# Moving the work at the two edges of the expert stages, and 16-bit comparison flags in the router

## The chip, the cores and the metric

The kernel runs on one core of one Trainium2 chip. The metric is the device time in microseconds (us) of one execution, median of several; a lower number is better.

## The reference

`x` has 4 batches of 512 tokens with 128 features. Six stages follow one another, each on a layer norm of the running `x`, each with a residual:

```python
x = x + 0.5 * ffn0(layernorm(x))   # 8 experts + 1 shared, top-2 router
x = x + attention(layernorm(x))    # 16 heads, latent q/k, rotary part
x = x + 0.5 * ffn0(layernorm(x))
x = x + 0.5 * tree(layernorm(x))   # 8 trees, depth 7
x = x + mixture(layernorm(x))      # 9 shifted gated products, a layer norm of its own
x = x + 0.5 * tree(layernorm(x))
...
# ffn0: every expert is silu(x @ w1) * (x @ w3) @ w2, times the router's weight
scores = softmax(x @ router_w)
sel = top_k(scores + expert_bias, 2)    # the weight is the score, without the bias
# tree: silu(x @ W_in.T + b_in), masked to the path that the signs of the logits take, @ W_out.T
```

## The kernel before

The six stages are called moe0, attn, moe1, tree0, mix and tree1 (`p` = 0 to 5). Each walks over the batches (`b` = 0 to 3), and every matrix is feature-major: 128 features on the partitions, 512 tokens in a row. A matrix product in full precision is three products of a high and a low part (`three`, L1416 to L1418). So each hidden tile is split: ScalarE copies out the high part (`hidden_high`, `nodes_high`, L620), GpSimd subtracts to get the low part (`hidden_low`, L511; in a tree L610), and TensorE multiplies high, high and low by the down weights (`down_mm`, L1531, L1532, L1534; in a tree `tree_out`, L1547, L1548, L1553).

There is no scheduler: every engine runs its own instruction list, written out by hand, strictly in order, and waits on semaphores. Where a line stands in an engine's list decides what waits behind it.

An expert stage takes nine experts `i` = 0 to 8 a batch, numbered `j` = 9b + i, so the last two of a stage are j = 34 and 35. For each, TensorE makes the gate and up products, ScalarE the silu (L728), VectorE two products (L1183 with the router's weight, L1187 the hidden tile). `down_mm` follows three experts behind. The sum over the nine stays in one bank; ScalarE copies it out (`tail_copy`, the copy `yT<-bank`, L620), TensorE transposes it to token-major (`tail_T`, L1411 on `yT`), VectorE adds it to `X` (`tail_add`, L982).

The norm of a finished batch is a chain over all engines: VectorE `statistics` (L948) and `aggregate` (L959 to L963), GpSimd `rstd_of` (L471) and `shift_of` (L476), ScalarE `normalised` (four ACTIVATEs, L627), TensorE `xn_T` (L1411 on `xn`), ScalarE `x_high` (copy `xhi<-bank`), VectorE `x_low` (L975). Each stage begins on batch 0 while the norm of batches 2 and 3 is still going on.

The router (`router_1`, `router_2`, L1039 to L1070) runs on VectorE, once a batch, eight times in all. Its third part makes two 128x256 flag tiles in `rcmp` (L1061 greater, L1062 equal), multiplies one by a constant triangle `before` (L1064), adds them (L1065) and counts (L1067).

In attention a batch has eight head pairs `pr`. TensorE makes the scores (L1665) in two parts, ScalarE exponentiates each (L791, part 0 1.02 us, part 1 1.45 us), VectorE clips (L1218, L1219), TensorE multiplies by the values (L1685). The queries and keys of the next batch are prepared in between (`prepare`, `queries_high`, `roped` L1094, `rotated` L495, `rot_high`, `rotated_low` L501).

In a tree stage, per tree `t`: TensorE `count` (L1815) and `logits` of the next tree, ScalarE two silus (`leaf_or_node`, L851), VectorE `decide` (L1285) and two masks (L1331), ScalarE `nodes_high`, GpSimd two low parts, TensorE `tree_out` two trees behind. The tree's input weights `tin` come in four pieces (ScalarE `weights_high`, GpSimd `weights_low` L489); piece k serves trees 2k and 2k + 1.

## Time and profile before

| | us |
|---|---|
| median of 3 runs | 613.63 (613.18 to 613.65) |
| the profiled execution | 608.82 |
| its span, first to last instruction | 607.0 |
| TensorE busy in it | 570.7 |
| mean granted clock in it | 0.969 |

A profile is one execution. A granted clock of 1.00 is 2.4 GHz on TensorE, 0.50 is 1.2 GHz. A releaser is what a wait ended on; idle time of an engine that is not the bottleneck costs nothing. The first seam (moe0 to attn) lies at 107 to 131 us, the second (moe1 to tree0) at 333 to 353 us.

### The profile page before, as it was taken

How to read it: one execution, taken by the hardware profiler on the slowest of the kernel's cores; microseconds unless marked ns; L12 is line 12 of the kernel's file. 1: busy time of each engine (PE TensorE's matmuls, PEld its weight loads, DVE VectorE, ACT ScalarE, POOL GpSimd, SP SyncE). 2: the span in 40 equal slices, each digit the busy share in tenths (PEclk: the TensorE clock that was granted, in tenths of full speed). 3: DMA queues.
4: the chain of work that ended last, by engine and by line, in shares of the span. 5: the costliest groups of instructions: out<-in, count | busy, mean ns of one | idle time of the engine just before them, and what ended most of it. 6: DMA issues, size and time to landing. Idle time of an engine off the chain costs nothing.

```text
span 607.0 us, 9856 instructions
## 1 busy us (share of the span) xinstructions
PE 570.7 (94%) x3076; PEld 416.6 (69%) x3076; DVE 462.1 (76%) x990; ACT 446.4 (74%) x750; POOL 335.4 (55%) x296
## 2 busy tenths in 40 slices
PE   7889999899999999989999899999999989999997
PEld 4668787554555454767788577777787776777775
DVE  5978886586879879498887687787847768877675
ACT  3577766668878878478767787878866659887774
POOL 3354566510002000176767798889854446988885
PEclk8899999858999989999999999999999999999999
DMA  7413324554555510604512000000000000000000
GB/s 253 151 42 115 140 71 163 131 144 103 122 146 132 144 32 2 252 3 138 195 48 108 1 2 0 2 1 2 2 0 2 1 1 2 0 2 18 18 18 18
DMA packets 22052, 41.32 MB, mean 68 GB/s; under 512 B 3184, under 2 KB 7920, under 8 KB 21168
## 3 DMA queue, kind: packets, MB, share of 16 engines
q1 hardware_dynamic: 22000, 40.69, 22.6%
q8 instruction: 25, 0.41, 0.3%
q14 instruction: 27, 0.22, 0.1%
HBM read 33.21 MB, written 7.47 MB: 67 GB/s over the span
## 4 chain that ended last, share of the span: by engine, by line
PE 59%; issue 12%; POOL 11%; ACT 10%; DVE 8%; POOLq 0%; DVEq 0%; ACTq 0%
PE bank L1416 8%; PE bank L1418 7%; PE bank L1417 7%; PE bank L1685 7%; POOL QS L610 5%; PE bank L1665 5%; PE bank L1411 5%; POOL up_lo L610 3%; PE bank L1547 3%; PE bank L1553 3%; PE bank L1548 3%; ACT xn L627 2%; PE bank L1531 2%; PE bank L1534 2%; ACT work L791 2%
## 5 line engine op out<-in xcount | busy, mean ns | idle before, releaser
L511 POOL TENSOR_TENSOR QS<-work,KS 128x512 fp32r<-128x512 f32 x72 | 93.0, 1293 | 108.8 <-ACT KS L620 107.2
L610 POOL TENSOR_TENSOR QS<-work,KS 128x512 fp32r<-128x512 f32 x86 | 110.9, 1314 | 25.4 <-ACT KS L620 25.0
L620 ACT ACTIVATE KS<-work 128x512 fp32r<-128x512 f32 x160 | 96.1, 629 | 25.6 <-DVE work L1187 25.4
L851 ACT ACTIVATE work<-bank,tb_s 128x512 f32<-128x512 f32 x128 | 81.4, 688 | 29.9 <-PE bank L1418 28.0
L1331 DVE SCALAR_TENSOR_TENSOR work<-bank,limit_s,work 128x512 f32<-128x512 f32 x128 | 89.7, 742 | 2.5 <-ACT work L851 1.1
L791 ACT ACTIVATE work<-bank 128x1024 f32<-128x1024 f32 x64 | 77.6, 1246 | 15.1 <-PE bank L1685 11.1
L1285 DVE TENSOR_SCALAR dec<-bank,tb_s 128x512 bf16<-128x512 f32 x64 | 48.0, 749 | 40.6 <-PE bank L1418 40.0
L1416 PE MATMUL bank<-xhi,tin_s 128*128 128x512 f32 x128 | 62.3, 486 | 0.0
L1416 PE MATMUL bank<-xhi,up_hi 128*128 128x512 f32 x144 | 61.3, 425 | 0.9 <-DVE work L1183 0.6
L1218 DVE SCALAR_TENSOR_TENSOR work<-work,caps_s 128x256 f32<-128x256 f32 x64 | 44.9, 701 | 21.0 <-ACT work L791 20.2
L1417 PE MATMUL bank<-xlo,up_hi 128*128 128x512 f32 x144 | 57.8, 401 | 0.0
L1418 PE MATMUL bank<-xhi,up_lo 128*128 128x512 f32 x144 | 57.6, 400 | 0.0
L471 POOL TENSOR_TENSOR rstd<-veps,mhalf 128x4 f32<-128x4 f32 x24 | 26.8, 1116 | 52.7 <-DVE veps L963 52.7
L610 POOL TENSOR_TENSOR up_lo<-work,up_hi 128x512 fp32r<-128x512 f32 x40 | 51.1, 1301 | 5.8 <-ACT up_hi L620 5.6
L1187 DVE TENSOR_TENSOR work<-work,bank 128x512 f32<-128x512 f32 x72 | 49.4, 686 | 6.5 <-ACT work L728 1.9
L1418 PE MATMUL bank<-xhi,tin_s 128*128 128x512 f32 x128 | 50.5, 395 | 0.0
L1417 PE MATMUL bank<-xlo,tin_s 128*128 128x512 f32 x128 | 50.1, 392 | 0.0
L1665 PE MATMUL bank<-QS,KS 36*128 36x256 f32 (+3 forms) x256 | 44.8, 413 | 4.8 <-ACT work L791 3.7
L1685 PE MATMUL bank<-work,v_aug 128*32 128x256 f32 (+3 forms) x512 | 47.0, 467 | 1.3 <-ACT avT L620 1.3
L1665 PEld LDWEIGHTS bank<-QS,KS 36*128 36x128 f32 x256 | 27.3, 204 | 28.2 <-issue 14.3
L1183 DVE TENSOR_TENSOR work<-bank,tin_s 128x512 f32<-128x512 f32 x62 | 42.5, 685 | 5.1 <-DMA tin_s<-g_rows 2.0
L728 ACT ACTIVATE bank<-bank 128x512 f32<-128x512 f32 x64 | 37.4, 584 | 10.8 <-PE bank L1418 10.3
(168 smaller groups left out, 1335.6 us busy)
## 6 DMA issues: line engine op xcount, KB each, us to landing
tin_s<-g_rows SPq DMA_DIRECT2D x31, 512.0 KB, 5.8
QS<-q_rows SPq DMA_DIRECT2D x24, 96.0 KB
KS<-k_rows SPq DMA_DIRECT2D x24, 96.0 KB
q_rows<-mix_w SPq DMA_DIRECT2D x8, 256.0 KB, 2.5
k_rows<-mix_w SPq DMA_DIRECT2D x8, 256.0 KB, 2.2
QS<-q_rows SPq DMA_DIRECT2D x8, 192.0 KB
KS<-k_rows SPq DMA_DIRECT2D x8, 192.0 KB
X<-in_x SPq DMA_DIRECT2D x4, 256.0 KB, 6.2
```

What stands on the lines that cost most here:

```text
L511: nc.gpsimd.tensor_tensor(node_lo[j % LAG], h_s[:, j % 4, :], node_hi[j % LAG].bitcast(F32), ALU.subtract).then_inc(s["h_lo"], 1)
L610: nc.gpsimd.tensor_tensor(node_lo[j % NODES], h_s[:, j % 4, :], node_hi[j % NODES].bitcast(F32), ALU.subtract).then_inc(s["h_lo"], 1)
L620: return nc.scalar.activation(dst, src, ACT.Copy, **kw)
L791: nc.scalar.activation(pb[:, pr % 4, banks.start * L:banks.stop * L], bank[:, banks, :].rearrange("p a l -> p (a l)"), ACT.Exp, scale=QK_S ...
L851: nc.scalar.activation(act_s[:, j % 4, :], bank[:, j % 4, :], ACT.Silu, bias=tb[:, i:i + 1]).then_inc(s["silu"], 1)
L1187: V.tensor_tensor(h_s[:, j % 4, :], a, g_ps if i else u_ps, ALU.mult).then_inc(s["h"], 1)
L1331: V.scalar_tensor_tensor(h_s[:, j % 4, :], bank[:, 6 + t % 2, :], limit[:, c:c + 1], act_s[:, j % 4, :], ALU.is_lt, ALU.mult).then_inc(s[" ...
L1416: mm(dst, whi, hi, start=True, stop=False)
L1417: mm(dst, whi, lo, start=False, stop=False)
L1418: return mm(dst, wlo, hi, start=False, stop=True)
L1665: ins = mm(dst, KS[r, pr, kt * P:(kt + 1) * P], QS[r, pr, kt * P:L], start=True, stop=True)
L1685: ins = mm(bank[32 * q:32 * q + 32, psR, kt * P:L], v_aug[:, kt, 4 * g + q, :], src, start=(kt == 0), stop=(kt == 2))
```

## The change

Three things are changed; `n0` is 4(p + 1).

1. End of both expert stages. On VectorE the statistics of batch 2, its aggregation and, in moe0, the two rotary products are issued behind the hidden products of experts 34 and 35 instead of ahead of them. On GpSimd rstd and shift follow the last low part. In moe0 ScalarE issues the load of the exponential's table (the one-element `warm` activation) before the last high copy; before, it stood behind the norm of batch 2.
2. Start of attention and of tree0. The norm of batch 2 (`normalised`, `xn_T`, `x_high`, `x_low`) is taken out of the handover and put into the new stage: in attention at pairs 0 to 3, in tree0 at trees 0 to 2. The copy of the last expert sum follows the first exponential or the first silus. In tree0 the last piece of `tin` is split at trees 1 and 2 instead of ahead of the stage, and the chain of the next norm in batch 0 is one tree later.
3. Router. `rcmp` and a copy of the triangle (`before_f`, made once) are 16-bit floats.

```diff
@@ -217,7 +217,9 @@
         rt = sb("rt", [P, 8, TT, NE])
-        rcmp = sb("rcmp", [P, 2, TT, NE, NE])
...
+        rcmp = sb("rcmp", [P, 2, TT, NE, NE], BF16)
+        before_f = sb("before_f", [P, NE, NE], BF16)
         rsum = sb("rsum", [P, 4, TT])
@@ -517,9 +519,6 @@
                                 shift_of(n0 + b - 2)
-                            if last and i == 8:
-                                rstd_of(n0 + b - 1)
-                                shift_of(n0 + b - 1)
                             if first and p == 0 and i == 6:
@@ -540,11 +539,11 @@
                     over_batches(p, body)
+                    rstd_of(n0 + NB - 2)
+                    shift_of(n0 + NB - 2)
                     if p == 0:
...
                         rotated_low(1)
-                    else:
-                        weights_low("tin", 3)
                 elif ph == "attn":
@@ -597,10 +596,12 @@
                                         mixture_rstd(NB - 1)
-                                elif t == (2 if final else 4) and (not final or b == 1):
+                                elif t == (2 if final else 4 if b else 5) and (not final or b == 1):
                                     n = n0 - 1 if final else n0 + b - 1
...
                                     shift_of(n)
+                                if not final and b == 0 and t == 2:
+                                    weights_low("tin", 3)
                                 if final and last and t == TREES - 1:
@@ -770,10 +771,10 @@
                     over_batches(p, body)
+                    if ahead:
...
+                        nc.scalar.activation(warm[:], mhalf[:, 0:1], ACT.Exp)
                     hidden_high(NB - 1, NX - 1)
-                    normalised(n0 + NB - 2, NB - 2)
-                    if p > 0:
-                        weights_high("tin", 3)
                 elif ph == "attn":
@@ -796,8 +797,7 @@
-                                x_high(n0 - 2, NB - 2, psR)
+                                tail_copy(p, 0)
                                 rot_high(1)
@@ -808,6 +808,11 @@
+                            if first and pr == 0:
+                                normalised(n0 - 2, NB - 2)
+                            if first and pr == 2:
+                                x_high(n0 - 2, NB - 2, psH)
                             if pr in (4, 6) or pr in (0, 2) and not first:
@@ -830,8 +835,6 @@
                                 weights_T(S["moe1"], 0, psT)
-                    nc.scalar.activation(warm[:], mhalf[:, 0:1], ACT.Exp)
-                    tail_copy(p, 0)
                     more = p < n_phases - 1
@@ -861,23 +864,24 @@
                         if first:
-                            if not late:
-                                tail_copy(p, b)
                             leaf_or_node(0, 0)
-                            if late:
-                                tail_copy(p, b)
+                            tail_copy(p, b)
                         for t in range(TREES):
...
                                 tail_copy(p, b)
-                            if t == 6 and not final:
+                            if t == (7 if first else 6) and not final:
                                 normalised(n0 + b - 1, before_of(b))
...
                             nodes_high(b, t)
-                            if first and not final and t == 0:
...
-                                x_high(n0 - 2, NB - 2)
+                            if first and not final:
...
+                                if t == 0:
+                                    normalised(n0 - 2, NB - 2)
+                                if t == 1:
+                                    x_high(n0 - 2, NB - 2)
+                                    weights_high("tin", 3)
                             if late and t == 2:
@@ -888,7 +892,7 @@
                                 x_high(n0 - 1, NB - 1)
-                            if t == 6 and not final:
+                            if t == (7 if first else 6) and not final:
                                 x_high(n0 + b - 1, before_of(b))
@@ -1061,7 +1065,7 @@
                 elif part == 2:
-                    step(V.tensor_tensor(rcmp[:, 1], rcmp[:, 1], before[:].unsqueeze(1).to_broadcast([P, TT, NE, NE]), ALU.mult))
+                    step(V.tensor_tensor(rcmp[:, 1], rcmp[:, 1], before_f[:].unsqueeze(1).to_broadcast([P, TT, NE, NE]), ALU.mult))
                     step(V.tensor_tensor(rcmp[:, 0], rcmp[:, 0], rcmp[:, 1], ALU.add))
@@ -1153,11 +1157,6 @@
                                     tail_add(p, b, False)
-                                if last and i == 7:
-                                    wait_apart(dve, x_new, chain - NB + 2)
-                                    statistics(chain + 1, before_of(b))
-                                if last and i == 8:
-                                    aggregate(chain + 1)
                             if ahead:
@@ -1167,8 +1166,6 @@
                                     keys_low(0, psT)
-                                if last and i in (7, 8):
-                                    roped(1, i - 7, (psR, psT)[i - 7])
                             j = NX * b + i
@@ -1185,6 +1182,13 @@
                             V.tensor_tensor(h_s[:, j % 4, :], a, g_ps if i else u_ps, ALU.mult).then_inc(s["h"], 1)
+                            if last and i == 7:
+                                wait_apart(dve, x_new, chain - NB + 2)
+                                statistics(chain + 1, before_of(b))
+                            if last and i == 8:
+                                aggregate(chain + 1)
+                            if ahead and last and i in (7, 8):
+                                roped(1, i - 7, (psR, psT)[i - 7])
@@ -1202,6 +1206,8 @@
                         dve.wait_ge(setup_p, 4)
+                        V.tensor_copy(before_f[:], before[:]).then_inc(setup_v, 1)
+                        dve.wait_ge(setup_v, 2)
                         for part in range(4):
@@ -1233,9 +1239,9 @@
                                 aggregate(n0 + b - 2)
+                            if first and pr == 3:
+                                x_low(n0 - 2, NB - 2, psH)
                             clip(b, pr, 0)
-                            if first and pr == 0:
-                                x_low(n0 - 2, NB - 2, psR)
                             if pr == 1 and not last:
@@ -1308,11 +1314,12 @@
                                     tail_add(p, 0, False)
-                                if not (final and b == 1) and t == 3:
+                                d = int(first)
+                                if not (final and b == 1) and t == 3 + d:
                                     tail_add(p, b, False)
-                                if not final and t == 4:
+                                if not final and t == 4 + d:
                                     statistics(n, xb)
-                                if not final and t == 5:
+                                if not final and t == 5 + d:
                                     aggregate(n)
@@ -1330,7 +1337,7 @@
                                                        act_s[:, j % 4, :], ALU.is_lt, ALU.mult).then_inc(s["mask"], 1)
-                            if t == (5 if late else 1) and first:
+                            if t == (5 if late else 2) and first:
                                 x_low(n0 - 2, NB - 2)
@@ -1338,8 +1345,10 @@
                                 tail_add(p, b, False)
-                            if not final and t == 7:
+                            if not final and not first and t == 7:
                                 x_low(n, xb)
+                            if not final and b == 1 and t == 0:
+                                x_low(n0 - 1, NB - 1)
                     over_batches(p, body)
@@ -1734,7 +1743,11 @@
                             if pr == 0 and first:
-                                tail_T(p, b, True, psR)
+                                shared(x_new, n0 - NB, psR)
+                                tail_T(p, b, False, psR)
+                            if pr == 2 and first:
+                                shared(x_lo_ready, n0 - 1, psH)
+                                xn_T(n0 - 2, psH)
                             if pr == 5 and first:
@@ -1775,8 +1788,6 @@
                     down_mm(p - 1, NX * NB - 1)
-                    shared(x_lo_ready, n0 - 1, psR)
-                    xn_T(n0 - 2, psR)
                     pe.wait_ge(y_sb, ysb)
@@ -1830,15 +1841,15 @@
-                            if first and t == (4 if final else 0):
+                            if first and t == (4 if final else 1):
                                 xn_T(n0 - 2)
-                            if t == (7 if final and b == 1 else 2):
+                            if t == (7 if final and b == 1 else 3 if first and not final else 2):
                                 if final and b:
...
                                 xn_T(n0 - 1)
-                            if t == 6 and not final:
+                            if t == (6 if b else 7) and not final:
                                 xn_T(n0 + b - 1)
```

## Rows read from the trace of the kernel before

**Rows 1.** The page: busy time of each engine over the span.

```profile
PE 570.7 (94%) x3076; PEld 416.6 (69%) x3076; DVE 462.1 (76%) x990; ACT 446.4 (74%) x750; POOL 335.4 (55%) x296
```

**Rows 2.** Windows: stretch, length, busy engines, granted clock (PEclk), DMA share, GB/s.

```profile
117.00:140.00 23.00, 21.75 (x99) 12.94 (x97) 14.33 (x33) 16.00 (x19) 3.27 (x3) 0.50 0.58 148
...
335.00:347.00 12.00, 9.41 (x40) 6.04 (x39) 6.84 (x16) 8.36 (x18) 7.97 (x8) 1.00 0.00 1
...
222.00:226.00 4.00, 4.00 (x20) 1.55 (x18) 1.15 (x3) 2.83 (x4) 0.00 (x0) 0.57 0.00 0
```

**Rows 3.** Timeline (start, length, us), first seam, VectorE.

```profile
111.17 0.37 DVE L959 BATCH_NORM_AGGREGATE mv<-stats 128x2 f32<-128x6 f32 x4
...
112.32 0.68 DVE L1183 TENSOR_TENSOR work<-bank,tin_s 128x512 f32<-128x512 f32 x1
```

**Rows 4.** Timeline, first seam, GpSimd and ScalarE.

```profile
113.22 1.02 POOL L471 TENSOR_TENSOR rstd<-veps,mhalf 128x4 f32<-128x4 f32 x1
...
114.47 1.27 POOL L511 TENSOR_TENSOR QS<-work,KS 128x512 fp32r<-128x512 f32 x1
115.71 1.28 POOL L495 TENSOR_TENSOR lgT<-ck_x,lgT 128x512 f32<-128x512 f32 x1
...
114.56 1.65 ACT L627 ACTIVATE xn<-X,shift,rstd 128x128 f32<-128x128 f32 x4 [0.18 <-POOL shift L476]
116.23 1.28 ACT L833 ACT_TABLE_LOAD   x1
...
117.63 0.58 ACT L620 ACTIVATE yT<-bank 128x512 f32<-128x512 f32 x1
...
120.01 1.46 ACT L791 ACTIVATE work<-bank 128x1536 f32<-128x1536 f32 x1
```

**Rows 5.** Timeline, first seam, TensorE.

```profile
115.80 0.49 PE L1534 MATMUL bank<-QS,down_hi 128*128 128x512 f32 x1 [0.64 <-POOL QS L511]
...
118.26 1.71 PE L1665 MATMUL bank<-QS,KS 36*128 36x256 f32 x8 [0.91 <-ACT yT L620]
...
121.35 1.05 PE L1411 MATMUL bank<-ident_s,yT 128*128 128x128 f32 x4
...
130.51 1.21 PE L1665 MATMUL bank<-QS,KS 36*128 36x256 f32 x6
```

**Rows 6.** Timeline, second seam, VectorE, GpSimd and ScalarE.

```profile
335.89 0.37 DVE L959 BATCH_NORM_AGGREGATE mv<-stats 128x2 f32<-128x6 f32 x4
...
336.44 0.69 DVE L1183 TENSOR_TENSOR work<-bank,tin_s 128x512 f32<-128x512 f32 x1
...
337.95 1.01 POOL L471 TENSOR_TENSOR rstd<-veps,mhalf 128x4 f32<-128x4 f32 x1
...
339.19 1.30 POOL L489 TENSOR_TENSOR tin_s<-work,tin_s 128x512 fp32r<-128x512 f32 x1
...
343.12 2.42 ACT L851 ACTIVATE work<-bank,tb_s 128x512 f32<-128x512 f32 x4
345.40 1.17 ACT L620 ACTIVATE KS<-work 128x512 fp32r<-128x512 f32 x2
```

**Rows 7.** Timeline, second seam, TensorE.

```profile
341.76 0.50 PE L1534 MATMUL bank<-QS,down_hi 128*128 128x512 f32 x1 [1.32 <-POOL QS L511]
...
346.54 0.39 PE L1815 MATMUL bank<-dec,path_s 128*128 128x512 bf16 x1 [0.45 <-DVE dec L1285]
...
349.95 0.38 PE L1815 MATMUL bank<-dec,path_s 128*128 128x512 bf16 x1
```

**Rows 8.** The comparison tile: ns min/median/max, first and last start, form.

```profile
L1064 DVE TENSOR_TENSOR rcmp<-rcmp,before_s x8: 406/964/992, 14.2 to 306.3; 128x256 f32<-128x256 f32 x8
L1065 DVE TENSOR_TENSOR rcmp<-rcmp x8: 424/425/1394, 14.7 to 307.4; 128x256 f32<-128x256 f32 x8
```

**Rows 9.** Timeline, attention, TensorE: the scores, part 1, pair 0, batches 1, 2.

```profile
151.56 0.82 PE L1665 MATMUL bank<-QS,KS 36*128 36x256 f32 x6
...
180.86 0.82 PE L1665 MATMUL bank<-QS,KS 36*128 36x256 f32 x6
```

## The prediction

> **What bounds the kernel now.** I read the page first. TensorE is busy in 94% of the span, the next engine in 76% [rows 1], so the time goes where TensorE waits or runs slowly. The chain of waits leaves TensorE only at the stage edges, in the first batches of the expert stages, in attention and in the last stages. The change touches the first two of these. The windows then show what the edges cost [rows 2]. Around the second seam TensorE is busy 9.41 of 12.0 us, at the full clock. After the first it looks busy (21.75 of 23.0 us), but at a granted clock of 0.50, that is 1.2 GHz; it fell while TensorE waited at the handover. A busy row at 0.50 is not a good one: four transposes take 1.05 us there [rows 5]. Last I read both seams engine by engine, and ask for each moved line what waits behind it.
>
> **First seam, the handover.** On VectorE the aggregation starts at 111.17 and the last expert's first product at 112.32 [rows 3]: aggregation and rotary product put 1.15 us ahead of h(35). Issued behind it, they make h(35) some 1.1 us earlier. (The statistics and the other rotary product, in front of expert 34, only pass behind h(34): they still stand ahead of 35.) ScalarE's high part moves along. On GpSimd rstd and shift took 113.22 to 114.47 [rows 4]; they filled a gap in which it waited for that high part, so their leaving frees nothing here, and the low part moves by the same 1.1 us, from 114.47 to 113.4. TensorE's last down product goes from 115.80 [rows 5] to 114.7. Behind it stands the copy of the sum, yT. Before, ScalarE first normalised (1.65 us from 114.56), loaded the table (1.28 us) and copied at 117.63 [rows 4]. Now the table is loaded ahead of h(35), where ScalarE waits anyway for some 2 us: cost nothing; without that cover, 1.3. The norm is gone from here, so the copy starts when the sum is there, at 115.5, and TensorE's scores at 116.2 instead of 118.26 [rows 5]: 2.1 us gained.
>
> **What is late next.** The second part of the first exponential stands behind `rot_high`, which waits for GpSimd. There rstd and shift now run behind the low part: 113.4 + 1.27 + 1.25, then the rotation 1.28 [rows 4], is 117.2. ScalarE's copy (0.6) ends at 117.85, so this exponential moves from 120.01 [rows 4] to 117.9: again 2.1. The norm (1.65) comes behind it; TensorE has the values of batch 0 to make meanwhile, 12 small products, 2.6 us at half clock, so it is covered; without that cover it costs its 1.65. But the transposes of xn, which ran while TensorE waited for ScalarE, now stand in pair 2 between two score parts. At half clock that is 0.85 us of TensorE's own time, as for the four of yT [rows 5]. The scores of pair 3, before at 130.51 [rows 5], come at 129.2: of 2.1 us, 1.3 are left. The queue of SP is passed by no wait; its copies of pairs 4 to 7 wait for the last down product and start 1.1 us earlier. I take -1.3, ends 0 and -2.1.
>
> The clock is not improved by this. The pause between the last down products and the first scores is shorter at its end, but TensorE does less in it (the transposes have left). I take the same 23 us at 0.50.
>
> **Second seam, the handover.** On VectorE the aggregation costs 0.55 us ahead of expert 35 (335.89 to 336.44) [rows 6]. On GpSimd, which is the bottleneck here, the list was low part 34, rstd and shift (337.95 to 339.19), `tin` piece 2 (1.30), low part 35. rstd and shift, 1.24, leave, and the start is 0.55 earlier; so the last down product goes from 341.76 [rows 7] to 340.0: 1.75 gained. The last `tin` piece (1.3 on GpSimd, 0.6 on ScalarE) serves trees 6 and 7; at tree 2 it is in time, and costs nothing.
>
> **What takes its place.** In tree 1 TensorE now stands at the transposes of xn, and behind them are count and logits of all later trees. After 340.0 it has a count, a pair of logits, a count and a pair: 14 products. A product of 512 columns takes 0.23 us (346.54 to 349.95 holds 13 of them and four transposes, 0.44 [rows 7]). With two short waits for decision and silus it is free at 343.95. ScalarE: the logits of tree 1 are there at 342.2, two silus (2.42 for four [rows 6]) waiting also for the decision end at 343.45, two high copies (1.17 [rows 6]; the masks are there in time) at 344.6, the norm (1.65 as in [rows 4]) at 346.25. So TensorE waits 2.3 us. Its transposes take 0.44, and the count of tree 2 starts at 346.75 instead of 346.54 [rows 7]. Everything gained is spent: the old order had the norm done during the wait for the sum and paid in two small pauses, the new one pays in one. ScalarE is then behind by three copies, but the high parts of trees 1 and 2 come just ahead of `tree_out`, which is two trees later. I take +0.2, with ends -1.0 (silus and copies closer together) and +1.0 (ScalarE's lag reaches `tree_out`). The later norm of batch 0 (one tree on) and its `x_low` in batch 1 have some 6 us until TensorE asks: nothing.
>
> **Router.** L1064 and L1065 become all 16-bit. Undisturbed they take 406 and 424 ns for 256 elements, disturbed by GpSimd up to 992 and 1394 [rows 8]. Each may save between nothing and half of its 0.42; a good part is fixed, so I take 0.12. The comparisons still read 32-bit scores, and the count reads one element after the other: nothing. Of eight rounds only two stand where VectorE is the bound, the second of moe0 and the first of moe1: -0.3 with what the first brings forward, ends 0 and -1.5, since a shorter L1064 may let L1065 start before GpSimd and escape its 1 us. The copy into `before_f`, some 0.2, is made while TensorE has four products at half clock: nothing.
>
> The Trainium skill, VectorE: DVE Perf Modes, "The perf-mode tier table", has 16-bit `tensor_tensor` in SBUF at two elements a cycle and `tensor_reduce` at one; 128 cycles saved at its 0.96 GHz is an estimate of 0.13 us each, by which the sum stays the same.
>
> **Sum.** -1.3 + 0.2 - 0.3 = -1.4. The profiled execution takes 608.82, which would become 607.4 (span 605.6). The median lies 4.81 above it, in things the profile doesn't show; I take the difference over: 613.63 - 1.4 = 612.2.
>
> **Rivals.** (a) The clock at the first seam comes back earlier or never falls. Batch 0 of attention takes 33.3 us (118.26 to 151.56) and the next, with more in it, 29.3 [rows 5, 9], so 4 us hang on it. For: it isn't tied to this pause alone; at 222 it fell with TensorE busy all the time, and was back within 4 us, at a mean of 0.57 [rows 2]. Against: still a pause with little in it. Taking 3 of the 4: 609.2.
> (b) The first seam brings nothing. With norm, `x_high` and `rot_high` between its exponentials (1.65 + 0.6 + 0.6), ScalarE rather than TensorE sets pairs 1 to 3, and eats the 1.3. For: ScalarE has no spare time at the start of the new pairs. Against: at half clock TensorE is the slower. 613.5.
> (c) Slower: the clock falls in the second seam, at 346, behind the 2.3 us wait. There TensorE has no idle time, so each us at 1.2 GHz costs 0.5. It cancels the gain from a stretch of 2.8 us, and passes +0.2% from 5.3 us. One stretch as at 222 (a mean of 0.57 over 4 us is 3.4 us at 0.50 [rows 2]) costs 1.7: 613.9. Two such cost 3.4: 615.6. For: before, the clock fell at the other seam after a similar stretch. Against: here TensorE was idle 1.3 us before 341.76 [rows 7] and the clock held [rows 2].
> [...]
>
> **How the numbers follow.** "Faster" and "slower" are by over 0.2%, 1.2 us, about what a measurement of this kernel can tell from no change: below 612.4, above 614.9. Forecast 0.42 (612.2, spread 611 to 613.3 by its bounds: 0.27 faster, 0.15 same), (a) 0.22, (b) 0.14, (c) with one stretch 0.10, with two 0.12, in which I put all that delays the trees. Faster 0.50, same 0.38, slower 0.12. The range takes in (a) down to 609.0 and ends at 614.6, leaving out its lower end and the double (c).
>
> **What would show it.** After: the last down product at 114.7 and the first scores at 116.2; the exponential behind the rotation at 117.9; a clock of 0.50 for some 23 us; the scores of pair 3 at 129.2. Second seam: last down product 340.0 less what came before, then a gap of 2.3 us ahead of the transposes of xn, and the count of tree 2 at +0.2 against the seam's start. L1065 at 0.3 us. The prediction is wrong if the clock's stretch changes, if TensorE doesn't wait at the transposes in tree 1, or if ScalarE is busy through pairs 0 to 3.

## The result, and the profile after

| | before | after |
|---|---|---|
| median of the first 4 executions, us | 613.64 (613.18 to 614.43) | 605.64 (605.16 to 607.32) |
| ratio of these, 95% interval | | 0.9878 (0.9838 to 0.9918) |
| the profiled execution, us | 608.82 | 607.32 |
| its span and mean granted clock | 607.0, 0.969 | 605.5, 0.975 |
| all executions of the study: number, mean with standard error | 185, 612.93 ± 0.20 | 39, 608.53 ± 0.44 |
| their median, lowest and highest | 613.2, 607.4, 617.4 | 608.0, 604.7, 614.4 |

Forecast: 612.2 (609.0 to 614.6). Between the two traces the span falls by 1.5 us, just as forecast (605.6). That agreement is luck: the second trace also has 7 us less at 1.2 GHz (2 x span x (1 - clock), see below), which the forecast had left as it was. The measured 8.0 us contain something else, and the last two lines are the key: one execution of either kernel lies anywhere in a range of 10 us, so neither a single trace nor four executions stand for a kernel. (The 185 and the 39 are all executions of both in the experiments below, for the changed kernel with its first four; three of all that ran took 697 to 1358 us and are left out, and 11 slow ones, over 1.5% above the fastest of their kernel, are kept: without them before has 612.8, and the two kernels with attention's end filled 608.0 and 608.9 instead of 609.4 and 611.1.)

The page after, busy time and the clock in 40 slices:

```profile
PE 567.5 (94%) x3060; PEld 414.6 (68%) x3076; DVE 461.8 (76%) x991; ACT 446.0 (74%) x750; POOL 337.2 (56%) x296
...
PEclk8899999959999989999999999999999999999999
```

Windows of the changed kernel, to set against [rows 2] (columns as there):

```profile
117.00:140.00 23.00, 20.84 (x113) 11.90 (x111) 14.90 (x33) 16.86 (x23) 4.54 (x4) 0.63 0.58 152
335.00:347.00 12.00, 9.16 (x38) 6.43 (x39) 7.88 (x16) 8.97 (x18) 7.89 (x8) 1.00 0.00 1
220.00:224.00 4.00, 4.00 (x21) 1.81 (x20) 1.24 (x4) 2.97 (x4) 0.00 (x0) 0.61 0.00 0
```

The clock behind the first seam has a mean of 0.63 instead of 0.50. Here it fell at 121.9 and stayed down for 17 us; before, it fell at 116.4, for 24 us.

The first seam after, timeline of ScalarE, GpSimd and TensorE (start, length, us), against [rows 4, 5]. Its first line is the last up product, from which I measure:

```profile
110.33 0.39 PE L1427 MATMUL bank<-xhi,up_lo 128*128 128x512 f32 x1
...
111.32 1.28 ACT L776 ACT_TABLE_LOAD   x1
...
113.36 0.63 ACT L621 ACTIVATE KS<-work 128x512 fp32r<-128x512 f32 x1 [0.54 <-DVE work L1184]
...
114.07 1.29 POOL L513 TENSOR_TENSOR QS<-work,KS 128x512 fp32r<-128x512 f32 x1 [1.38 <-ACT KS L621]
...
115.42 0.50 PE L1543 MATMUL bank<-QS,down_hi 128*128 128x512 f32 x1
...
115.95 0.60 ACT L621 ACTIVATE yT<-bank 128x512 f32<-128x512 f32 x1
...
116.60 1.05 PE L1674 MATMUL bank<-QS,KS 36*128 36x256 f32 x8 [0.69 <-ACT yT L621]
...
116.78 1.28 POOL L497 TENSOR_TENSOR lgT<-ck_x,lgT 128x512 f32<-128x512 f32 x1
...
118.62 1.43 ACT L792 ACTIVATE work<-bank 128x1536 f32<-128x1536 f32 x1
...
128.82 1.21 PE L1674 MATMUL bank<-QS,KS 36*128 36x256 f32 x6
```

The same product before:

```profile
109.57 0.39 PE L1418 MATMUL bank<-xhi,up_lo 128*128 128x512 f32 x1
```

The start of moe0's last up product (expert 35) differs from trace to trace by up to 2 us in the unfilled kernels, in either order, so I compare distances from it. To the last down product: 5.09, before 6.23. To the scores: 6.27, before 8.69. To the exponential behind the rotation: 8.29, before 10.44. To the scores of pair 3: 18.49, before 20.94.

The second seam after, GpSimd, ScalarE and TensorE, against [rows 6, 7], again from the last up product on:

```profile
332.87 0.39 PE L1427 MATMUL bank<-xhi,up_lo 128*128 128x512 f32 x1
...
335.65 1.29 POOL L491 TENSOR_TENSOR tin_s<-work,tin_s 128x512 fp32r<-128x512 f32 x1
...
336.90 1.31 POOL L513 TENSOR_TENSOR QS<-work,KS 128x512 fp32r<-128x512 f32 x1
338.18 1.00 POOL L473 TENSOR_TENSOR rstd<-veps,mhalf 128x4 f32<-128x4 f32 x1
...
338.26 0.50 PE L1543 MATMUL bank<-QS,down_hi 128*128 128x512 f32 x1
...
342.62 1.64 ACT L628 ACTIVATE xn<-X,shift,rstd 128x128 f32<-128x128 f32 x4
...
344.31 0.66 PE L1420 MATMUL bank<-ident_s,xn 128*128 128x128 f32 x4 [2.01 <-ACT xn L628]
...
344.80 0.38 PE L1826 MATMUL bank<-dec,path_s 128*128 128x512 bf16 x1
...
347.79 0.39 PE L1826 MATMUL bank<-dec,path_s 128*128 128x512 bf16 x1
...
351.24 0.38 PE L1826 MATMUL bank<-dec,path_s 128*128 128x512 bf16 x1
```

Before, that product and the count of tree 4:

```profile
334.62 0.39 PE L1418 MATMUL bank<-xhi,up_lo 128*128 128x512 f32 x1
...
352.94 0.39 PE L1815 MATMUL bank<-dec,path_s 128*128 128x512 bf16 x1
```

From the up product the last down product comes after 5.39 us, before 7.14: 1.75 gained. The next line of TensorE with a long wait is that of xn in tree 1, for 2.01 us. The count of tree 2 comes 11.93 us after the up product, before 11.92, and that of tree 4 18.37, before 18.32.

The flags, ns min/median/max, against [rows 8]:

```profile
L1068 DVE TENSOR_TENSOR rcmp<-rcmp,before_f x8: 274/842/855, 15.4 to 304.6; 128x256 bf16<-128x256 bf16 x8
L1069 DVE TENSOR_TENSOR rcmp<-rcmp x8: 291/292/1269, 15.8 to 305.5; 128x256 bf16<-128x256 bf16 x8
```

### The profile page after: what moved, and what is told of

Read it like the earlier page. It is cut to its first block, busy times and chain, and to the rows that moved or that the text cites. A ratio compares the mean times of both kernels' runs of the same rounds, so it can differ in the third digit from the quotient of the medians.

```text
span 605.5 us, 9842 instructions
## 1 busy us (share of the span) xinstructions
PE 567.5 (94%) x3060; PEld 414.6 (68%) x3076; DVE 461.8 (76%) x991; ACT 446.0 (74%) x750; POOL 337.2 (56%) x296
## 4 chain that ended last, share of the span: by engine, by line
PE 52%; issue 16%; POOL 16%; ACT 10%; DVE 6%; POOLq 0%; DVEq 0%; ACTq 0%
PE bank L1425 7%; PE bank L1694 7%; POOL QS L611 6%; PE bank L1427 6%; PE bank L1426 6%; PE bank L1674 5%; PE bank L1420 4%; POOL QS L513 3%; POOL up_lo L611 3%; PE bank L1556 3%; PE bank L1562 3%; PE bank L1557 3%; ACT work L792 2%; ACT xn L628 2%; PE bank L1528 1%
```

## The experiments

**How a time is split.** Every execution comes with its span and its mean granted clock. The clock has two levels, so the time at 1.2 GHz is 2 x span x (1 - clock): 607.0 x 0.031 x 2 = 38 us in the first trace. In the 185 executions of before the span follows this time along a line, span = 592.2 + 0.412 x (time at 1.2 GHz), with a scatter of 1.0 us about it. (A us at 1.2 GHz costs less than the half us that a busy TensorE would lose.) So for each kernel the table gives its mean, its mean time at 1.2 GHz, what this makes by the slope against the 45.9 us of before ("clock"), and how far its executions lie off that line ("schedule"). Standard errors: 0.5 to 1.2 us in the mean (0.2 for before), some 0.3 in "schedule", 1.3 to 2.9 us in the time at 1.2 GHz (0.5 and 1.2 us for before and after). "Clock" and "schedule" are a bookkeeping by the line of before, not two measured causes.

| kernel | n | mean, us | at 1.2 GHz, us | clock | schedule |
|---|---|---|---|---|---|
| before | 185 | 612.93 | 45.9 | 0 | 0 |
| after | 39 | 608.53 | 36.8 | -3.7 | -0.7 |
| first seam alone | 12 | 610.56 | 40.0 | -2.4 | +0.1 |
| second seam alone | 12 | 612.57 | 43.9 | -0.8 | +0.5 |
| router alone | 12 | 612.13 | 42.6 | -1.3 | +0.5 |
| first seam, order of VectorE and GpSimd only | 12 | 613.01 | 42.8 | -1.3 | +1.4 |
| both seams | 12 | 609.99 | 39.4 | -2.7 | -0.3 |
| first seam and router | 12 | 609.21 | 39.5 | -2.6 | -1.1 |
| after, norm kept at the second seam | 12 | 609.48 | 39.3 | -2.7 | -0.8 |
| after, first pause +1.5 us | 12 | 613.33 | 45.0 | -0.4 | +0.8 |
| after, first pause +4.3 us | 12 | 617.31 | 51.7 | +2.4 | +2.0 |
| after, first seam filled | 12 | 608.94 | 33.4 | -5.1 | +1.1 |
| after, end of attention filled | 11 | 609.37 | 35.2 | -4.4 | +0.9 |
| after, both filled | 12 | 611.14 | 35.2 | -4.4 | +2.6 |
| before, first seam filled | 12 | 610.39 | 35.5 | -4.3 | +1.7 |

**Which part does it, and what is a typical execution of before?** First the kernel before, unchanged:

> The kernel before, unchanged, for a second trace. Its profiled execution took 608.82, its other executions 613.2 to 614.4, so the first trace may be of an untypical one. Theory A (what I carried over: the 4.8 us lie outside what the trace shows): 613.6, and the span minus the first trace's 607.0 is spread over no one place. Theory B (the 4.8 us are time at 1.2 GHz that the first trace happened not to have): a span near 612, a mean granted clock of 0.95 to 0.96 instead of 0.969, and one or two more stretches at 0.50, at the first seam or near 222.

A mean of 614.31 over twelve (609.1 to 617.4), and 613.35 over the 35 that ran between them. Windows of this trace, TensorE only (length, busy, clock), behind the first seam and in the last batch of attention:

```profile
132.00:140.00 8.00, 8.00 (x45) 0.50 0.48 149
140.00:148.00 8.00, 8.00 (x59) 0.74 0.30 67
212.00:220.00 8.00, 6.93 (x53) 0.79 0.43 83
220.00:228.00 8.00, 8.00 (x58) 0.66 0.00 0
```

The first trace had 23.9 us at 1.2 GHz behind the first seam and 3.4 in attention's last batch; this one has 27.3 and 10.2, and is 3.5 us longer. Theory B holds in the main: of the 4.8 us that I carried over, 3.4 are time at 1.2 GHz of which the first trace happened to have little (37.6 us instead of 45.9), 0.7 are the scatter about the line, and by 0.7 the first median lies above the mean of the 185.

The first seam alone:

```diff
-                            if last and i == 8:
+                            if last and i == 8 and not (p in (0,)):
                                 rstd_of(n0 + b - 1)
...
+                            if last and p in (0,):
...
+                                    aggregate(chain + 1)
...
+                            if first and pr == 0:
+                                normalised(n0 - 2, NB - 2)
```

> Only the first seam reordered (VectorE, GpSimd, table load, norm of batch 2 into pairs 0 to 3); second seam and router as before. Theory A (schedule alone, the two profiles): the stretch at 1.2 GHz begins 5.5 us later and the handover is 2.1 us shorter, about -1.3 to -2.5: 611 to 612.3. Theory B (all the unforeseen 6 us hang on the clock at the first seam): 606 to 608, with a mean clock of 0.975. Theory C (they come from the router or the second seam): 612.

610.56, 2.4 below before (± 0.6). It lies between A and B; by the split all of it is clock (± 0.3), although the handover is 2.4 us shorter in its trace too.

The second seam alone (the same with `p in (2,)` and the tree part of the diff):

```diff
+                                if t == 0:
+                                    normalised(n0 - 2, NB - 2)
+                                if t == 1:
+                                    x_high(n0 - 2, NB - 2)
+                                    weights_high("tin", 3)
```

> Only the second seam reordered (norm of batch 2 and the last input weights into trees 0 to 2). The two profiles give +0.05 for it (1.70 against 1.75 gained ahead of it). Theories A and B: 613.5 to 613.8. Theory C (the second seam has part of the unforeseen gain, since its pause no longer lets the clock fall in a typical execution): 608 to 611, and the clock of the run before shows a stretch at 0.50 near 345 that this one lacks.

612.57, 0.4 below (± 0.9): no gain to be seen. Theory C's 608 to 611 is not borne out.

The router alone:

```diff
-        rcmp = sb("rcmp", [P, 2, TT, NE, NE])
+        rcmp = sb("rcmp", [P, 2, TT, NE, NE], BF16)
+        before_f = sb("before_f", [P, NE, NE], BF16)
```

> Only the 16-bit flags and the 16-bit triangle. The marker ahead of the second seam came 1.75 us earlier after the whole change. Theory A: -0.3 (613.3), the rest of that is the first seam's. Theory C: the router carries 2 us or more of the gain, 611 or less: VectorE is ahead in the first batches of both expert stages, L1065 at some 0.3 us. Theory B is indifferent: 613.3.

612.13, 0.8 below (± 0.6). The two 16-bit operations take 274 and 291 ns here as in the changed kernel, as expected, and from moe1's first up product to its last it is 89.1 us, and 89.2 in the traces with 32 bits. What it may gain is again at 1.2 GHz, and not certain.

**Do the parts add up?**

> The changed kernel, unchanged, for twelve executions instead of four and a second trace. In the first set every execution splits into time lost at 1.2 GHz (half of the time spent there, from span and mean clock) and a rest that hardly moves: the 35 of before average 45.9 us at 1.2 GHz and a rest of 588.6, seam 1 alone 39.8 and 588.9, the router alone 42.7 and 589.0, seam 2 alone 43.8 and 588.9. Theory D (the whole gain is time at 1.2 GHz, and the parts add up): 45.9 - 6.1 - 3.2 - 2.1 = 34.5 us at 1.2 GHz, a rest of 589, 608 us. Theory E (together they do more, as the four executions say): 29 us at 1.2 GHz, 606. Theory A (schedule, clock the same for both kernels): 612.

609.43 (± 0.8), beside 612.84 for the 35 of before that ran between them: 3.4 less, not 8.0. Its trace has 20.5 us at 1.2 GHz behind the first seam, and 17.1 in attention's last batch, where the clock is down for all of the second window:

```profile
117.00:140.00 23.00, 22.12 (x110) 12.83 (x108) 15.27 (x33) 17.72 (x25) 3.24 (x3) 0.56 0.58 150
213.00:229.00 16.00, 16.00 (x84) 9.72 (x83) 6.79 (x17) 7.54 (x12) 0.00 (x0) 0.50 0.02 4
```

TensorE is busy for all 16 us of it, so no pause stands inside this stretch. One stands ahead of it: the clock fell at 212.2, 1.7 us behind a wait of 1.00 us for the exponential, which ended at 210.5.

> Both seams reordered, router in 32 bits. Theory D: 613.5 - 3 - 1 = 609.5, with 37.7 us at 1.2 GHz. Theory E, if the router's part only matters together with the seams: 609 or more, and the next run would be near 606; if it doesn't: 606.

> First seam reordered and 16-bit flags; second seam as before. The second seam itself never shows a clock below 1.00 in six traces, so it should bring only its schedule: Theory A and E: within 0.5 us of the changed kernel, 606. Theory D: 613.5 - 3 - 1.4 = 609.

609.99 (the edits `p in (0, 2)`, `rcmp` in 32 bits) and 609.21 (`p in (0,)`, 16 bits). The three parts alone sum to -2.4 - 0.4 - 0.8 = -3.6, the whole is -4.4 ± 0.5. Theory D holds within the errors (1.2 us in the sum): they add up, and the first seam has the largest part, -2.4 ± 0.6. The second seam between these kernels is worth -0.6 ± 1.1 (610.56 to 609.99) and -0.7 ± 0.9 (609.21 to 608.53).

Of the first seam only the order on VectorE and GpSimd:

```diff
+                    if p in (0,):
+                        rstd_of(n0 + NB - 2)
+                        shift_of(n0 + NB - 2)
```

> Of the first seam only the reorder on VectorE and GpSimd (statistics, aggregation and rotary products behind the hidden products; rstd and shift behind the last low part); norm of batch 2, table load and copy of the sum as before. By the schedule the last down product comes 0.4 to 1.1 us earlier, but the copy of the sum waits behind the norm, whose rstd is now 1.3 us later: +0.5 to +1.3 us at the scores. Theory A: 614 to 615. Theory D (the time at 1.2 GHz follows the length of this pause): longer pause, no less of it, 614 or more; if it is 611, the pause isn't what decides.

613.01, no gain: the last down product comes 1.1 us earlier (5.1 us after the up product instead of 6.2), but ScalarE's norm stands ahead of the copy of the sum and waits for the later rstd. TensorE, in the timeline:

```profile
114.39 0.46 PE L1545 MATMUL bank<-QS,down_hi 128*128 128x512 f32 x1
117.33 1.00 PE L1422 MATMUL bank<-ident_s,xn 128*128 128x128 f32 x4 [2.48 <-issue]
119.29 1.71 PE L1676 MATMUL bank<-QS,KS 36*128 36x256 f32 x8 [0.95 <-ACT yT L623]
```

The order on these two engines brings nothing without the norm's move on ScalarE. This run also speaks against a simple rule. From the last down product to the scores it takes 4.90 us (before 2.46), of which TensorE waits 3.4, and Theory D asked for 614 or more with no less time at 1.2 GHz than before. There are 42.8 ± 1.7 us of it, not more than the 45.9 of before.

**The scatter.**

> The changed kernel again, for a third trace and twelve more executions. Its first four executions gave 605.64 (8.0 below before), the next twelve a mean of 609.43 beside 612.84 for before (3.4 below). Theory S (the schedule brings 1.5 us, as three numbers of the traces say: first seam -1.5, second -0.1, router 0; the rest is the scatter of the time at 1.2 GHz, and four executions were too few): a mean near 610 to 611. Theory T (the time at 1.2 GHz is shorter for good, by some 5 to 8 us, after the first seam): a mean of 609 to 609.5 and some 39 us at 1.2 GHz beside 45 for before. If the mean is near 606, the first four were typical, and neither holds.

> As the run before it: theory S a mean of 610 to 611, theory T 609 to 609.5. It gives a fourth trace, in which the stretch at the first seam is 17 to 20.5 us by theory T (five traces with the short handover: 20.5, 17.1, 17.1, 17.1, 20.5; five with the long one: 23.9, 27.3, 17.1, 17.1, 23.9), and up to 27 by theory S.

> The kernel before again: a mean of 612.5 to 614.3 as in three sets. Its trace: at the first seam 17 to 27 us at 1.2 GHz; from the last up product of expert 35 to the first up product of moe1 137 to 140 us (theory S and T), against 133 to 139 in the changed kernel.

608.70 and 608.34 for the changed kernel, 611.02 for before (and 613.43 for the 33 between them). All four traces of the changed kernel together show behind the first seam 17.1, 20.5, 17.1 and 17.1 us at 1.2 GHz, the three of before 23.9, 27.3 and 23.9. Before lies under its expected 612.5 to 614.3, and from moe0's last up product to moe1's first its third trace has 135.8 us, not 137 to 140. Theory T holds even so: the gain of clock is lasting, 36.8 ± 1.2 us against 45.9 ± 0.5. The first four executions were also low by chance, with 28 to 30 us at 1.2 GHz: if I draw four of the 35 later ones and four of before at random, their medians lie 8.0 or more apart in some 5 of 100 draws, and 4.5 apart in the middle.

**Does the pause at the first seam set the clock?** ScalarE is held up ahead of the copy of the sum, in the changed kernel:

```diff
                             if first and pr == 0:
+                                for k in range(16):
+                                    nc.scalar.activation(pauses[:, k:k + 1], mhalf[:, 0:1], ACT.Exp)
                                 tail_copy(p, 0)
```

> The changed kernel with 16 activations of one element, 0.2 us each, ahead of ScalarE's copy of the sum at the first seam: the handover is lengthened by 3.0 us, more than the change takes out of it (2.1 to 2.4). Only the result of those 16 is unused; all else is computed. Theory S: 609.4 + 3.0 = 612.4, with the same 39 us at 1.2 GHz. Theory T (a longer handover makes the stretch longer): 612.4 + 2.5 = 615, with 44 us or more at 1.2 GHz.

Timeline, TensorE and ScalarE:

```profile
114.35 0.44 PE L1546 MATMUL bank<-QS,down_hi 128*128 128x512 f32 x1
117.01 1.40 PE L1677 MATMUL bank<-QS,KS 36*128 36x256 f32 x8 [2.23 <-ACT yT L622]
...
114.89 1.59 ACT L802 ACTIVATE pauses<-mhalf 128x1 f32<-128x1 f32 x16
```

The sixteen took 1.59 us, half of what I had expected: the distance from the last down product to the scores grows by 1.5 us, from 1.18 to 2.66 (before: 2.46, with a us of transposes in it). The time grows by 4.8 ± 0.8 us: 1.5 off the line, which is just the pause, and 3.4 in clock, from 36.8 to 45.0 us at 1.2 GHz. So with a pause as long as before, the time at 1.2 GHz is as long as before (45.9). Where it returns is another matter. The trace does not have it behind the seam, where the stretch is 17.1 us as in the changed kernel, but in attention's last batch, with 17.1 us (before: 3.4, 10.2 and 3.4). Its windows, TensorE only (length, busy, clock):

```profile
132.00:140.00 8.00, 7.76 (x58) 0.84 0.55 160
212.00:220.00 8.00, 8.00 (x52) 0.57 0.25 34
220.00:228.00 8.00, 8.00 (x36) 0.50 0.00 0
```

One trace can't tell whether that is chance. That a longer pause put into the changed kernel lengthens the stretch right behind it is seen in the next run alone.

With 48 of them:

> As the run with 16 activations, with 48: those 16 took 1.59 us, so 4.8 us here, and the first seam's pause, 1.18 us in the changed kernel from the start of the last down product to the scores and 2.66 us with the 16, becomes 5.8. With the 16 the mean rose from 608.5 to 613.3, the time at 1.2 GHz from 36.8 to 45.2 us. Theory T (the pause sets the time at 1.2 GHz step by step): 3.2 us more of pause, and as much again at 1.2 GHz as before: 613.3 + 3.2 + 4 = 620, over 52 us at 1.2 GHz. Theory U (it only matters whether the clock falls early in attention or late; 45 us is what the long pause costs, not more): 613.3 + 3.2 = 616.5, with 45 us.

Timeline, TensorE, and then a window of all engines (clock third from the right):

```profile
121.11 1.64 PE L1677 MATMUL bank<-QS,KS 36*128 36x256 f32 x8 [5.00 <-ACT yT L622]
```

```profile
116.00:148.00 32.00, 26.66 (x122) 15.80 (x121) 17.21 (x38) 24.56 (x75) 5.50 (x6) 0.53 0.50 126
```

5.50 us from the last down product to the scores, a mean of 617.31 ± 0.8, 51.7 us at 1.2 GHz (30.7 of them behind the seam). Neither theory holds as it stands: the time is nearer to U (616.5), the time at 1.2 GHz is T's (over 52). The first 1.5 us of pause cost 4.8 ± 0.8, the next 2.8 cost 4.0 ± 1.1; that the clock follows less steeply as the pause grows is within the errors.

All unfilled kernels, put in order by the distance from the last down product to the scores, say the same with one exception. At 1.18 us (after, first seam alone, both seams, first seam and router, norm kept) there are 36.8 to 40.0 us at 1.2 GHz. At 2.46 to 2.66 (before, second seam alone, router alone, first pause +1.5) there are 42.6 to 45.9, at 5.50 there are 51.7. The exception is the order of VectorE and GpSimd only, with 42.8 at 4.90.

**And the other way: no pause.** Products whose result nobody reads fill TensorE's waits at the seam, in both kernels:

```diff
+            def fill(bk, n):
+                for _ in range(n):
+                    mm(bank[:, bk, :], attw_hi[:, 4, :], xhi[:, 0:L], start=True, stop=True)
...
                 mm(bank[:, psO, :], down_lo[:, i, :], node_hi[j % LAG], start=False, stop=False)
+                if p == 0 and j >= NX * NB - 2:
+                    fill(2, 3)
                 pe.wait_ge(m["h_lo"], j + 1)
...
                     down_mm(p - 1, NX * NB - 1)
+                    fill(psH, 3)
```

> The changed kernel, and in the first seam TensorE makes products of 128x512 whose result nobody reads while it would wait: three between the second and third down product of experts 34 and 35, three behind the last, five behind the transposes of the sum (14 in all, 0.23 us each at the full clock, 3.2 us; about 2.5 us of it beside waits that are there, so +0.7 us by itself). In all ten traces TensorE runs at 1.2 GHz for 17 to 27 us from 116 to 122 us on, mean near 20, which costs half of that. Theory F (the pauses of the first seam make the clock fall): the stretch is gone or short, 20 us less at 1.2 GHz than the changed kernel's 37 to 40: 609.4 - 10 + 0.7 = 600. Theory G (the weak products of attention do it, with or without a pause): 609.4 + 0.7 = 610.

> The kernel before with the first seam filled: three products behind the second down product of experts 34 and 35 each, three behind the last, four behind the transposes of xn (13 in all, 3.0 us, some 2.6 beside waits). Its handover lasts 2.1 us longer than the changed kernel's. Theory F: the 24 us at 1.2 GHz go as well, 613.1 - 11 + 0.4 = 602.5, and what is left between it and the filled changed kernel (2 to 3 us) is the schedule alone. Theory G: 613.5. A third outcome, that filling keeps the clock in the changed kernel and not here, would say that the 2.1 us decide: then it stays near 613.

608.94 and 610.39. In before the filling takes 10.4 ± 2.0 us off the time at 1.2 GHz (45.9 to 35.5) and is 2.5 ± 0.8 us faster although it adds work; in the changed kernel it takes 3.4 ± 2.1 (36.8 to 33.4), which its own cost eats. So filling brings before as far down at 1.2 GHz as the change does, and gives it 2.5 of the 4.4 us. Theory F foretold 600 (602.5 for before), though, and this is far off: the clock falls all the same, only later. TensorE-only windows of the filled changed kernel:

```profile
116.00:124.00 8.00, 8.00 (x46) 1.00 0.61 143
124.00:132.00 8.00, 6.66 (x32) 0.61 0.69 181
132.00:140.00 8.00, 8.00 (x45) 0.50 0.40 125
```

It falls at 125.8 (in the other two kernels with this seam filled at 122.6 and 125.6) instead of 115.6 to 121.9, and stays down for 20.5 us. The first pairs of attention bring waits of their own (in the changed kernel 1.12, 0.37 and 0.54 us in pairs 0 to 2), and at 124 to 132 TensorE is idle for 1.3 of 8 us.

The last batch of attention, filled ahead of the router's and the values' products:

```diff
                                     shared(S["moe1"]["r_exp_in"], 1, psT)
+                                    fill(psT, 3)
                                     router_mm(
```

> The changed kernel, and in the last batch of attention three such products ahead of the router's first twelve (8 columns each, 0.11 us apart) and three ahead of the values' twelve: six in all, +1.4 us by themselves where TensorE has no pause. In the ten traces the clock falls 215 to 222 us in, while TensorE is busy all the time, for 3.4 us (four traces) to 17 us (two). Theory F2 (it falls because these twelve and twelve products keep TensorE busy with little in it): the stretch shrinks, by up to 10 us on average: 609.4 - 5 + 1.4 = 606. Theory G2 (whatever comes in attention, it falls): 611.

> Both fillings. If F and F2 hold: 600 - 3.6 = 597, with some 10 us at 1.2 GHz left, all in the first 30 us. If only F holds: 602. If neither: 611.5.

609.37 ± 1.2 and 611.14 ± 1.1. In the trace of the first there is no time at 1.2 GHz in that batch, the only one of all without; but its mean time at 1.2 GHz, 35.2 ± 2.8, can't be told from 36.8. Inconclusive on F2, and no gain. With both filled it is 2.6 ± 1.2 us slower than the changed kernel (0.4 without its four slowest executions), so there is no gain either.

**The second seam: could the 2 us wait be saved?** The norm stays ahead of tree0, the rest of the change is kept:

```diff
                     hidden_high(NB - 1, NX - 1)
+                    if p > 0:
+                        normalised(n0 + NB - 2, NB - 2)
+                        weights_high("tin", 3)
```

> The changed kernel, but in the second seam the norm of batch 2 and the last input weights stay where they were before (ahead of tree0); only the order on VectorE and GpSimd is changed there. The 2.0 us wait of TensorE at the transposes of xn in tree 1 goes; instead the copy of the sum stands behind the norm. From the last up product of expert 35 to the count of tree 4 both kernels take 18.3 to 18.4 us. I expect 17.3 to 18.8 here, and a time within 0.8 us of the changed kernel's 608.5, if the second seam only moves a wait; 606.5 or less would say that moving the norm there cost what the reorder brought.

609.48 ± 0.65, 0.95 ± 0.8 above the changed kernel and so no saving. The trace has a surprise (TensorE in the timeline, then a window of all engines, clock third from the right):

```profile
341.29 0.66 PE L1429 MATMUL bank<-ident_s,xn 128*128 128x128 f32 x4 [0.81 <-ACT xn L631]
...
343.44 0.58 PE L1434 MATMUL bank<-xhi,tin_s 128*128 128x512 f32 x1 [1.27 <-ACT work L859]
343.81 0.63 PE L1435 MATMUL bank<-xlo,tin_s 128*128 128x512 f32 x1
```

```profile
343.00:347.00 4.00, 3.56 (x9) 2.50 (x10) 3.51 (x6) 3.87 (x8) 1.97 (x3) 0.59 0.00 0
```

Two shorter waits, 0.81 and 1.27 us, take the place of one of 2.01, and behind them the clock falls for 3.4 us: products of 0.43 us each instead of 0.23. It brings the count of tree 4 to 19.97 us after the up product, outside the 17.3 to 18.8 that I expected.

That is my rival (c), but this one trace does not tie it to the norm's place. The kernel with both fillings has the second seam of the changed kernel, with its one wait of 2.01 us, and there the clock fell at 344.5, also for 3.4 us (all engines, clock third from the right):

```profile
343.00:349.00 6.00, 5.19 (x19) 4.04 (x19) 2.92 (x5) 5.63 (x12) 4.80 (x5) 0.72 0.00 0
```

Its count of tree 4 comes at 19.94. In the ten other traces with that seam, the four of the changed kernel among them, the clock holds.

## Why the prediction was wrong

**The seams' schedule: the marks right, the sum not.** The last down product at the first seam came 1.14 us earlier (forecast 1.1), the scores 2.4 (2.1), the exponential behind the rotation 2.15 (2.1), the table load cost nothing. The scores of pair 3 came 2.45 earlier, not 1.3, so this term was too small. The xn transposes do stand in pair 2 and take 1.11 us, but the stretch from the first scores to pair 3 is 12.2 us in both traces: the first scores and products now run at the full clock (1.05 us for the eight scores instead of 1.71). Even where the clock fell at the same point as before (the second trace of the changed kernel, 116.6) pair 3 is 2.2 us earlier. In the second seam 1.75 were gained as forecast, the wait in tree 1 is 2.01 (2.3), the count of tree 2 comes at +0.01 (+0.2), that of tree 4 at +0.05. L1068 and L1069 are each 0.13 us shorter where undisturbed (0.12), and moe1 is as long as before, 89.1 us against 89.2; the escape of L1069 from GpSimd didn't come (1269 ns at most). The Trainium skill, VectorE: DVE Perf Modes, "The perf-mode tier table", agrees: the estimate by it was 0.13.

Off the clock's line the whole schedule is worth -0.7 ± 0.2 us, against my -1.4, and the first seam alone +0.1 ± 0.3, against my -1.3. So the 2.4 us at the scores and at pair 3 don't add to what the clock gives. One thing that takes their place is seen in the traces, TensorE's waits at 118 to 132 us (us in total, times, longest), first before, then after:

```profile
PE bank L1665 <- ACT work L791: 0.3, 1, 0.3
```

```profile
PE bank L1674 <- ACT work L792: 2.0, 3, 1.1
```

Where TensorE runs at the full clock it waits for ScalarE's exponentials (2.0, 1.7 and 1.8 us in three traces of the changed kernel, 0.6 in the one whose clock fell at 116.6). I had two signs of being wrong that came, the clock's stretch and, in part, a ScalarE that is busy through pairs 0 to 3 (10.24 of 12.2 us, before 10.07); TensorE's wait in tree 1 is there as foretold.

**The clock: the step that failed.** "The clock is not improved by this. [...] I take the same 23 us at 0.50." This term was put at nothing, and I argued from how full TensorE is in the pause. What the runs show is that TensorE's waits at this seam count: 1.5 us of pause put back costs 3.4 us in clock, and filling the waits in the kernel before takes 10 us off the time at 1.2 GHz. The changed kernel has 36.8 us at 1.2 GHz instead of 45.9, which by the slope is 3.7 of its 4.4 us. Instead of the same 23 us behind the seam its traces have 17.1 (three) and 20.5. The pause's length alone is not the rule: with 4.90 us between the last down product and the scores, but the transposes of xn among them, there are 42.8 us. Rival (a) named the mechanism, with 3 us of gain and a chance of 0.22. Against it I held one trace, in which the clock was down throughout. For it I had said that at 222 the clock fell with TensorE busy; it was busy, but 8.9 us earlier a wait of 1.01 us for the exponential had ended. At the first seam, in turn, it fell at 116.4, during transposes that stand between two waits (0.64 and 0.91 us), and not in a wait.

**The carry-over and the chance of four executions.** "The median lies 4.81 above it, in things the profile doesn't show; I take the difference over." Most of it is shown: 3.4 us are time at 1.2 GHz, which scatters from execution to execution and of which the profiled one had 38 us where the mean has 45.9. A sum made against one trace carries that over unasked, as if a change couldn't touch it. The carried median itself was a fair base, 0.7 us above the mean of the 185. The trace also made the forecast look sharper than it could be: executions of one kernel scatter with a standard deviation of 2.7 us, so a median of four is uncertain by over a us whatever is changed. Of the 6.6 us between 612.2 and 605.64, 3.7 lie between the forecast and the changed kernel's mean of 608.5. That is the size of the clock part that I had not counted; the base, 0.7 too high, and the schedule, 0.7 too hopeful, happen to cancel. The other 2.9 are the chance of four executions. The chances as I gave them also add up to 0.49 faster and 0.39 same, not to 0.50 and 0.38.

**The rivals.** (b), the first seam brings nothing, is out for the time, since the first seam alone brings 2.4 ± 0.6 us. For the schedule by itself it is not: +0.1 ± 0.3, with ScalarE setting the first pairs where the clock holds. (c) did not occur in the four traces of the changed kernel, where the windows show 1.00 behind the 2.01 us wait. It occurred in one of the eleven traces with that seam, and once with the norm kept; so it is a matter of the execution, and I had its size about right: 1.6 us in the count of tree 4, against 1.7.

**What stays open.** Where in the kernel the 9 us at 1.2 GHz are saved is only partly shown. Behind the first seam the traces have 25.0 us on average before (three) and 18.0 after (four), 7 of the 9; but the router alone, the second seam alone and the changed kernel with 1.5 us more of pause, all with a long handover, have 17.1 each. In attention's last batch it is 3.4 to 10.2 us before and 3.4 to 17.1 after, which no experiment has settled; behind a wait of 1.0 us that all these traces have, the clock falls 1.3 to 1.8 us later in ten and 8.8 to 9.3 us later in nine. Why a longer distance with the transposes in it has no longer time at 1.2 GHz is open too. The profiled executions of before (607.4, 608.8, 612.3) also lie below its mean, so they show less of it than a typical one has. Why the router's 16 bits should touch the clock is not known either; its -0.8 ± 0.6 alone may be nothing. Two sets of twelve of the unchanged kernel before, 614.31 and 611.02, lie 3.3 ± 1.2 us apart, so a difference of a us or two in one set of twelve is weak evidence.

## What to carry to other kernels

Before a sum is made against a trace, split several executions into time at the lower clock and a rest (span and mean clock suffice), and ask of each pause of TensorE that a change makes shorter or longer whether the clock falls there: at this kernel's first seam 1.5 us of pause cost 4.8 us, and 4.3 us cost 8.8. Where the clock mostly holds (the second seam), a us gained at a handover is worth only what the next wait leaves of it, and that was nothing. A kernel whose executions scatter by 10 us needs dozens of them before a change of 4 us can be sized.

## What the runs showed of the hardware

- The same program has 34 to 60 us at 1.2 GHz from one execution to the next (the 185 of before), and 0.41 us of span per us of it.
- The clock can fall while TensorE is busy, some us behind a short wait: in attention's last batch it falls in 19 of 20 traces, for 3.4 to 17.1 us, 1.3 to 1.8 us or 8.8 to 9.3 us behind a wait of 1.0 us.
- The same wait of 2.0 us is followed by a fall in one execution (344.5, for 3.4 us) and by none in ten others.
- Sixteen activations of one element take 1.59 us in a row, 0.10 each, where a single one is shown with 0.20.
- Filling TensorE's waits with products moved the fall at the first seam from 115.6 to 121.9 us to 122.6 to 125.8 us and did not prevent it.
